# Cross attention: ScalarE writes the bf16 keys from PSUM, in place of a narrowing on GpSimd

## What was changed

The GpSimd function that narrowed `kT` to `k_bf` is removed. In its place ScalarE reads the key PSUM twice: first into `k_bf` (bf16), then into `kT` (fp32), with the same bias. The wait that the narrowing had on the rough scores of an earlier unit moves to ScalarE.

```diff
-            def narrow_keys(u, parity):
-
-                need(eng, max_ps, 4 * (u - 1))
-                eng.wait_ge(k_done, u + 1)
-                settle(eng, pool_tally)
-                eng.tensor_scalar(k_bf[:, parity], kT[:, parity], 1.0, 0.0, ALU.mult, ALU.add).then_inc(k_bf_done, 1)
...
             def body(i, parity, on):
                 if on(1):
                     rstd_of(i + 1)
-                    narrow_keys(i + 1, 1 - parity)
                     bias_out(i + 1)
...
             def keys(u, parity):
                 eng.wait_ge(k_ps, u + 1)
                 need(eng, score_ps, 2 * (u - 1))
-                need(eng, k_bf_done, u - 1)
+                need(eng, max_ps, 4 * (u - 1))
+                for ch in range(DC):
+                    last = eng.activation(k_bf[:, parity, ch], psK[:, ch * 2 * P:(ch + 1) * 2 * P].rearrange("p (b t) -> p b t", b=2),
+                                          ACT.Identity, bias=b_cols[:, 1, ch:ch + 1])
+                last.then_inc(k_bf_done, 1)
                 for ch in range(DC):
                     last = eng.activation(kT[:, parity, ch], psK[:, ch * 2 * P:(ch + 1) * 2 * P].rearrange("p (b t) -> p b t", b=2),
                                           ACT.Identity, bias=b_cols[:, 1, ch:ch + 1])
```

## The computation

```python
def _L0_xattn_ref(queries, keys, values, Wq, bq, Wk, bk, Wv, bv, Wo, bo):   # 16 heads of 16
    q = (queries @ Wq + bq).reshape(B, L, N_HEADS, HEAD_DIM).transpose(0, 2, 1, 3)
    k = (keys @ Wk + bk).reshape(B, S, N_HEADS, HEAD_DIM).transpose(0, 2, 1, 3)
    v = (values @ Wv + bv).reshape(B, S, N_HEADS, HEAD_DIM).transpose(0, 2, 1, 3)
    scores = jnp.einsum('bhld,bhsd->bhls', q, k) * SCALE
    weights = jax.nn.softmax(scores, axis=-1)
    out = jnp.einsum('bhls,bhsd->bhld', weights, v)
    return out.transpose(0, 2, 1, 3).reshape(B, L, D_MODEL) @ Wo + bo
...
x = x + gla(layernorm(x))
x = x + xattn(layernorm(x), ctx_1024, ctx_1024)
x = x + ffn(layernorm(x))
```

## Where the time went without the edit

| | |
|---|---|
| median of 3 runs | 1722.0 us (1718.71 to 1729.4) |
| profiled execution, own time | 1730.16 us |
| its span | 1728.1 us |
| mean granted TensorE clock | 0.966 |
| busy, PE / DVE / ACT / POOL, whole span | 91% / 78% / 68% / 50% |
| 780 to 811 us (two units): PE / DVE / ACT / POOL busy | 29.21 / 26.24 / 24.21 / 17.87 us of 31 |
| L761, keys out of PSUM, ACT | x128 in the kernel, mean 470 ns from 440 to 1310 us |
| L678, narrowing of the keys, POOL | x64, 39.6 us busy, mean 618 ns |

### Profiler output for the unedited kernel

How to read it: one execution, slowest core, us unless ns; L and a number is a source line. 1 busy time by engine, 2 the same in 40 slices (tenths; PEclk the granted TensorE clock), 3 DMA queues, 4 the chain that set the end, 5 groups by cost and what they waited for, 6 DMA issues and landing times. The chain is left out here.

```text
span 1728.1 us, 73675 instructions
## 1 busy us (share of the span) xinstructions
PE 1579.0 (91%) x27833; PEld 1261.0 (73%) x27833; DVE 1345.4 (78%) x2886; ACT 1182.7 (68%) x2617; POOL 870.8 (50%) x1810
## 2 busy tenths in 40 slices
PE   6999999997999999999999999999999945999997
PEld 5888888885777677777777767777677723788886
DVE  4899999993788888888888888888888863556553
ACT  3666666663877777777777777777777751567663
POOL 4566666661555655555555556555555535111111
PEclk9999999997999999999999999999999975899999
DMA  5540000000011011110111110111101124022221
GB/s 145 157 136 0 0 0 0 0 0 19 20 39 38 24 37 37 37 37 27 34 37 37 37 36 25 37 37 37 37 24 37 42 73 155 30 76 73 79 84 59
DMA packets 70988, 79.45 MB, mean 46 GB/s; under 512 B 7985, under 2 KB 61042, under 8 KB 70898
## 3 DMA queue, kind: packets, MB, share of 16 engines
q1 hardware_dynamic: 69362, 74.05, 13.6%
q0 software_dynamic: 1536, 4.10, 0.7%
HBM read 42.34 MB, written 35.92 MB: 45 GB/s over the span
## 5 line engine op out<-in xcount | busy, mean ns | idle before, releaser
L852 DVE TENSOR_REDUCE a_nmax<-a_psM 128x8 bf16<-128x1024 f32 x256 | 311.4, 1216 | 94.5 <-PE a_psM L991 92.5
L792 ACT ACTIVATE a_parts<-a_psO,a_half_rows 128x256 f32<-128x256 f32 x512 | 200.6, 475 | 129.8 <-DVE a_oT L868 96.2
L859 DVE RECIPROCAL a_rden<-a_parts 128x256 f32<-128x256 f32 x128 | 223.4, 1746 | 44.7 <-POOL a_parts L695 44.5
L782 ACT ACTIVATE a_pT<-a_psE 128x1024 f32<-128x1024 f32 x256 | 250.0, 1045 | 0.4 <-PE a_psE L1018 0.4
L695 POOL TENSOR_TENSOR a_parts<-a_parts 128x512 f32<-128x512 f32 x128 | 162.6, 1270 | 140.8 <-ACT a_parts L792 140.8
L1040 PE MATMUL a_psA<-a_w_o,a_oT 128*128 128x256 f32 x512 | 143.9, 404 | 44.7 <-DVE x_rows L874 42.8
L340 DVE TENSOR_TENSOR g_X<-g_X,g_fac 128x256 f32<-128x256 f32 (+1 forms) x384 | 153.4, 399 | 0.8
L1040 PEld LDWEIGHTS a_psA<-a_w_o,a_oT 128*128 128x128 f32 x512 | 87.2, 190 | 82.0 <-issue 67.4
L1010 PE MATMUL a_psE<-a_qz,a_kT 32*128 32x256 f32 x2048 | 146.7, 400 | 0.2 <-issue 0.2
L678 POOL TENSOR_SCALAR a_k_bf<-a_kT 128x512 bf16<-128x512 f32 x64 | 39.6, 618 | 206.6 <-ACT a_kT L761 186.9
L1030 PE MATMUL a_psO<-a_pT,a_v 128*32 128x128 f32 x4096 | 138.4, 276 | 5.4 <-ACT a_pT L782 1.5
(11 more groups left out here) (206 smaller groups left out, 3690.4 us busy)
## 6 DMA issues: line engine op xcount, KB each, us to landing
x_store<-x_rows SPq DMA_DIRECT2D x64, 260.0 KB, 2.8
x_rows<-in_x SPq DMA_DIRECT2D x64, 256.0 KB, 2.8
a_cT<-in_ctx_turned SPq DMA_DIRECT2D x64, 256.0 KB, 2.6
out_x<-x_rows SPq DMA_DIRECT2D x16, 1024.0 KB, 4.4
f_w<-in_L_ffn_w SPq DMA_DIRECT2D x2, 1024.0 KB, 11.4
f_work<-scratch_idx SPq DMA_DIRECT2D x1, 768.0 KB, 6.8
a_w_q<-in_L_xattn_Wq SPq DMA_DIRECT2D x1, 256.0 KB, 3.0
a_w_k<-in_L_xattn_Wk SPq DMA_DIRECT2D x1, 256.0 KB, 4.0
```

The source lines that it names most:

```text
L782: eng.activation(pT[:, r, 2 * pair:2 * pair + 2], psE[:, 2 * pair:2 * pair + 2].rearrange("p q (k t) -> p q k t", k=4), ACT.Exp).then_inc( ...
L792: last = eng.activation(parts[:, odd, what], psO[:, odd * 2 * P:(odd + 1) * 2 * P], ACT.Copy, scale=half_rows[:, half:half + 1])
L852: eng.tensor_reduce(out, psM[:].rearrange("p q (k s) -> p q k s", k=4), AX.X, ALU.max, negate=True).then_inc(nmax_done, 1)
L859: eng.reciprocal(rden[:], parts[:, 0, 1]).then_inc(rden_done, 1)
```

## Timing with the edit

Faster: a run takes 0.64% less time than it did.

The kernel after takes 1713.28 us (median of 6 runs, 1709.77 to 1718.56) against 1725.1 us for the kernel before (6 runs, 1718.71 to 1729.86): a ratio of 0.9936, 95% interval 0.9907 to 0.9966. By that ratio it is 0.64% faster, 11 us (the two medians lie 11.8 us apart), where 17 us were forecast. The profiled execution took 1713.34 us, its span is 1711.2 us, its mean granted TensorE clock 0.972.

The account below looks back on a forecast made before the run. The prediction took a ring of waits across ScalarE, GpSimd and VectorE to bound each cross-attention unit: 0.55 us gained less about 0.25 lost, taken as 0.27, times 64 is 17 us, 1722 to 1705, range 1690 to 1724.

Parts of the forecast that it names:

- The saved 0.62 us of narrowing: GpSimd in each cross-attention unit: the removed key narrowing frees 0.62 us, plus the wait of the bias add queued behind it.
- The ring of waits: Cross attention, 64 units of about 15.5 us: ScalarE parts, GpSimd join, VectorE reciprocal and oT, then next parts set unit length.
- The price on ScalarE: Two extra key PSUM reads, 0.76 us net a pair, delay the first copy of the parts about 0.2 us, 0.25 at most.
- the 0.56 us of idle time: ScalarE's wait for TensorE before the first copy of the parts, expected to absorb most of the extra reads' 0.76 us.
- the sum: Per cross-attention unit: 0.55 us gained less about 0.25 lost is 0.3 us, taken as 0.27; times 64, 17 us.
- the join's gain: GpSimd's join can start 0.09 us after the parts are copied, so 0.55 us earlier relative to that copy.
- the way from the query copies: Query copies start 0.25 us later and their GpSimd narrowing holds TensorE's rough scores; 0.27 us taken instead of 0.3.
- strongest way to slower: ScalarE's order becomes the bound: whole 0.76 us paid, up to 49 us, or 1771; half paid net, about 1745; slower: 0.10.

## Review

### Why the prediction was right, and where its size was off

The prediction said 1705 us with a range of 1690 to 1724; the kernel took 1713.28. The direction and the mechanism were right. The gain was 0.64%, which lies in "within 1%" (chance 0.44) and not in "faster by over 1%" (0.46).

**The cause.** The kernel became faster because GpSimd's join of the weighed values no longer waits behind work that waited for the keys. With GpSimd's order alone changed (bias add and small LayerNorm work ahead of the narrowing, nothing moved to ScalarE) the kernel took 1707.96 us against 1725.04, ratio 0.9907 (0.9872 to 0.9942), which is at least as large a gain as the change's (0.9936, 0.9907 to 0.9966). With the change in place, but a GpSimd copy of the keys put back in the old slot, it took 1760.29 us, ratio 1.0226. The saved 0.62 us of narrowing were not needed for it.

**The ring of waits.** The prediction took parts, join, reciprocal, product and next parts for the chain that sets a unit's length. Its first links behaved as forecast: the join started 0.08 us after the copy of the parts, and the reciprocal's idle time before it fell from 44.5 to 10.8 us over the kernel.

**The price on ScalarE.** The prediction charged up to 0.25 us per unit for the two extra reads of the key PSUM. Measured from the start of the key copies, the first copy of the parts moved from 1.89 and 1.81 us to 1.91 and 1.92: 0.02 to 0.11 us. The two reads add 0.73 us to the start of what follows. The room in front of the parts was larger than the 0.56 us of idle time that the timeline shows: neighbouring ScalarE instructions overlap, and from start to start the room was 0.68 us. The kernel with the order alone changed, which has no extra reads, is 0.08 us per unit shorter than the one after; that difference holds the price of the reads together with all else in which the two kernels differ, and the intervals of their run times overlap.

**The size of the gain, where the sum was off.** The join came 0.42 to 0.50 us earlier from the start of the key copies, more than the 0.3 net of the sum. But the sum then carried the join's gain to the unit's end nearly whole, 0.27 us per unit, and 0.139 arrived (15.354 to 15.215 us). Three things stand behind the join that the sum left out or held too small, one in its favour and two against it. That the forecast came as near as it did is in part luck, since they partly cancel.

- In its favour: before, a small VectorE copy (128x4) between the reciprocal and the product was held beside GpSimd's narrowing of the queries and took 0.71 to 0.80 us. With the earlier join it runs ahead of the narrowing and takes 0.16. So the product starts 0.92 us earlier in both kinds of unit, of which 0.42 to 0.52 are the join's and the rest the copy's.
- Against it: the product itself now meets the narrowing. In every second unit it fell 0.05 us behind the narrowing and took 1.27 us in place of 0.42; there the next parts started only 0.05 us earlier. In the other unit they started 0.91 us earlier, but the narrowing behind the product took 1.23 us in place of 1.04.
- Against it: the way from the query copies over that narrowing to the rough scores, the row maxima and the values ends at almost the same time. In the unit with the parts 0.91 us earlier, the rough scores came 0.34 us later and the values only 0.34 us earlier; TensorE stood waiting for the narrowing (0.35 us) and then for the maxima (0.43 us) before it could start the values. The prediction did name this way, and took 0.03 us off for it.

That the second way can bind is shown by a run too: with the narrowing made to wait for the product, no product was held and the parts were early in every unit, and yet the kernel took 1745.74 us, ratio 1.014, with the narrowing 0.52 to 0.75 us later. With the narrowing cut in half, which shortens both ways, it took 1703.19 us. How much of the missing 0.13 us per unit belongs to the held product, and how much to the late narrowing, stays open: no run took away the hold without moving or shortening the narrowing. Moving the small VectorE copy ahead of the reciprocal was meant to, and made the kernel slower, 1741.15 us, ratio 1.0103, because that copy ran into another GpSimd operation.

**The feared side.** The prediction's strongest way to slower was ScalarE's order becoming the bound. It did not: ScalarE was busy for 790 us of the 955 from 425 to 1380 us, and halving the narrowing, which leaves ScalarE's order and load as they are, shortened the unit by another 0.3 us.

### What to carry to other kernels

When an instruction is removed from an in-order queue, price what waited behind it, and what it waited for; the order alone may bring the gain without moving any work. Then take the forecast gain only as far as the next-longest way through the same unit, and look for the VectorE and GpSimd instructions that newly start within some tenths of a microsecond of each other, and for those that no longer do, since which of them starts first decides who pays. Measure the room ahead of a copy from start to start, because neighbouring instructions overlap.

### What the runs showed of the hardware

Some VectorE and GpSimd instructions hold each other up, and which of them starts first decides which one pays. VectorE's product of two SBUF tiles (128x256) takes 0.42 us alone and 1.27 us when it starts 0.05 us behind a GpSimd operation of 1.04 us; it then ends 0.28 us after that operation. When it starts 0.10 us ahead, it takes 0.42 us and the GpSimd operation 1.23. The profile gives GpSimd's durations only roughly, but the rough scores, which wait for this one, came 0.32 us later where it had started only 0.14 us later. A 128x4 copy on VectorE took 0.16 us alone and up to 1.23 us behind GpSimd. Not everything is held: the batch statistics beside the same GpSimd operation kept their 0.74 us (1008.50, behind its start at 1008.25), and a row maximum beside GpSimd's join (1010.16 and 1010.32) took 1.22.

The Trainium skill says in "SBUF — State Buffer", section "Who interferes with whom", that a VectorE instruction with two SBUF inputs contends with a GpSimd instruction that reads SBUF, and that issue order decides who blocks. It states there, of VectorE's two-port modes, that the first to issue holds the shared ports for its whole instruction and the other fully blocks. These rows agree that the two contend and that the second pays; for the product they show a little less than a full block, since it ends 0.28 us behind the GpSimd operation's shown end, where alone it takes 0.42.
